# A two-layer state-space, attention and experts kernel: another order in the second norm, and routed experts from step 100 instead of 92

## What was changed

In the second norm, ScalarE waits for `inv`, takes one square root into a spare column, and then goes through the chunks with squares one ahead of the root. VectorE makes the sums of chunks 1, 2 and 3 between the variances and scalings instead of each right before those of its neighbour. The routed experts start at step 100 and end at step 180 (92 and 172 before); `routed_step`, which counts from there, moves with them.

```diff
-PAIRS_FROM, PAIR_STEPS = 92, 80
+PAIRS_FROM, PAIR_STEPS = 100, 80
 PAIRS_TO = PAIRS_FROM + PAIR_STEPS
...
+            sc.wait_ge(inv_ready, 1)
+
             def squares(g):
...
-            squares(0)
+            sc.activation(small[:, 28:29], inv, ACT.Sqrt)
             for g in range(TILES // TB):
-                if g + 1 < TILES // TB:
-                    squares(g + 1)
-                root(g)
+                squares(g)
+                if g:
+                    root(g - 1)
+            root(TILES // TB - 1)
...
             chunk_sums(0)
-            for g in range(TILES // TB):
-                if g + 1 < TILES // TB:
-                    chunk_sums(g + 1)
-                chunk_variance(g)
-                chunk_scaled(g)
+            chunk_sums(1)
+            chunk_variance(0)
+            chunk_sums(2)
+            chunk_variance(1)
+            chunk_scaled(0)
+            chunk_sums(3)
+            chunk_variance(2)
+            chunk_scaled(1)
+            chunk_scaled(2)
+            chunk_variance(3)
+            chunk_scaled(3)
```

## The program it belongs to

```python
x = L0_attn_x                                   # (2, 1024, 128)
xn = _layernorm(x)
x = x + _L0_attn_ref(xn, ...) + _L0_ffn_ref(xn, ...)   # state-space scan both ways; 8 experts, top 1, and a shared one
xn = _layernorm(x)                              # the second norm: (x - mean) / sqrt(var + 1e-5)
x = x + _L1_attn_ref(xn, ...) + _L1_ffn_ref(xn, ...)
return x

# _L1_attn_ref: 16 heads of 8, 1024 keys, with a table of relative biases
energy = einsum('bhqd,bhkd->bhqk', q, k) + bias[None]
att = softmax(energy / (sqrt(C) * temp))
out = einsum('bhqk,bhkd->bhqd', att, v) @ Wp + bp

# _L1_ffn_ref: 64 experts of inner width 88, top 8 for every token, and a shared one
routed = einsum('eth,te->th', vmap(mlp)(Wg, Wu, Wd), rw)
out = routed + mlp(x, Sg, Su, Sd)
```

## Baseline

| | us |
|---|---|
| median of 3 runs | 1162.42 (1160.68 to 1165.53) |
| the profiled execution, its own time | 1162.69 |
| its span in the profile | 1160.9 |
| TensorE busy | 946.7 (82%) |
| VectorE busy | 925.9 (80%) |
| ScalarE busy | 747.2 (64%) |
| GpSimd busy | 453.6 (39%) |

### Profiler output for the unedited kernel

The page is one execution under the profiler, slowest core; times in us unless marked ns, Lnnn a source line. Parts: engine busy times, 40 slices in busy tenths (PEclk is TensorE's granted clock), DMA queues, the critical chain, the costliest instruction groups (busy, mean ns, idle before and its releaser), DMA issues.

```text
span 1160.9 us, 19053 instructions
## 1 busy us (share of the span) xinstructions
PE 946.7 (82%) x5806; PEld 579.4 (50%) x5806; DVE 925.9 (80%) x1950; ACT 747.2 (64%) x1479; POOL 453.6 (39%) x505
## 2 busy tenths in 40 slices
PE   0845389999999886977788689899999998877776
PEld 0513278888888774543122155556666663212213
DVE  7389999999999954767899669866676668989942
ACT  0587868888888404420477556666666666778895
POOL 0239500000000601067777633334444435777770
PEclk9967689999999996987799889999999999989999
DMA  8800011211210210281296357667776762334231
GB/s 291 304 17 18 6 46 56 72 56 58 71 56 25 66 29 0 111 157 60 52 147 156 71 155 187 188 185 206 201 207 201 198 178 63 68 68 66 61 60 37
DMA packets 95021, 123.49 MB, mean 106 GB/s; under 512 B 17427, under 2 KB 69611, under 8 KB 94891
## 3 DMA queue, kind: packets, MB, share of 16 engines
q1 hardware_dynamic: 65421, 72.49, 21.8%
q0 software_dynamic: 18432, 44.07, 12.5%
q10 hardware_dynamic: 11070, 5.73, 5.6%
HBM read 79.49 MB, written 43.13 MB: 106 GB/s over the span
## 4 chain that ended last, share of the span: by engine, by line
PE 34%; DVE 34%; POOL 11%; ACT 10%; issue 9%; DMA 2%; SPq 1%; ACTq 0%; DVEq 0%; POOLq 0%
DVE arena L1325 11%; POOL d_xs L579 11%; DVE nmh L1520 7%; PE psum L902 6%; PE psum L1141 6%; ACT arena L660 5%; DVE arena L1328 5%; PE psum L1092 4%; PE psum L1152 3%; PE psum L1130 2%; PE psum L1048 2%; PE psum L1073 2%; PE psum L967 2%; PE psum L843 1%; DVE arena L1587 1%
## 5 line engine op out<-in xcount | busy, mean ns | idle before, releaser
L1520 DVE TENSOR_REDUCE nmh<-psum 128x1 f32<-128x512 f32 x512 | 329.1, 685 | 60.6 <-PE psum L1048 46.1
L660 ACT ACTIVATE arena<-arena,ABC 128x256 f32<-128x256 f32 x608 | 254.5, 497 | 47.7 <-PE psum L902 23.8
L902 PE MATMUL psum<-arena 128*128 128x256 f32 x1024 | 230.2, 384 | 15.9 <-DVE arena L1328 9.3
L902 PEld LDWEIGHTS psum<-arena 128*128 128x128 f32 x1024 | 194.7, 192 | 44.9 <-DVE arena L1328 13.7
L1325 DVE SCALAR_TENSOR_TENSOR arena<-arena,decay 128x512 f32<-128x512 f32 x302 | 212.8, 746 | 2.6 <-ACT arena L660 2.2
L579 POOL DMA_INDIRECT d_xs<-xsT,slots x128 | 124.7, 974 | 83.1 <-issue 83.1
L590 POOL DMA_INDIRECT arena<-d_ys,slots x128 | 123.3, 964 | 41.9 <-issue 38.1
L1048 PE MATMUL psum<-arena 51*128 51x512 bf16 x512 | 104.4, 400 | 38.9 <-DVE nmh L1520 36.5
L606 POOL DMA_DIRECT2D d_ys<-xsT x96 | 69.2, 721 | 142.5 <-ACT xsT L770 136.5
L563 POOL DMA_INDIRECT xnT<-d_y,slots x16 | 17.5, 1095 | 251.1 <-DMA d_y<-xsT 246.5
L1328 DVE TENSOR_SCALAR arena<-arena 128x512 f32<-128x512 f32 x304 | 115.5, 423 | 0.0
(11 more groups left out here) (253 smaller groups left out, 1535.9 us busy)
## 6 DMA issues: line engine op xcount, KB each, us to landing
arena<-in_w SPq DMA_DIRECT2D x192, 152.0 KB, 3.2
d_xs<-zeros SPq DMA_DIRECT2D x50, 256.0 KB, 2.1
arena<-d_xs POOLq DMA_DIRECT2D x96, 128.0 KB, 3.3
d_ys<-xsT POOLq DMA_DIRECT2D x96, 128.0 KB, 3.2
corner_p<-d_runs ACTq DMA_DIRECT2D x27, 192.0 KB, 6.6
w_gu<-in_w_gu SPq DMA_DIRECT2D x13, 256.0 KB, 2.6
up<-in_w_gu SPq DMA_DIRECT2D x12, 256.0 KB, 2.7
d_parts<-arena SPq DMA_DIRECT2D x6, 512.0 KB, 2.6
```

The lines of the kernel that those rows point to most:

```text
L660: last = sc.activation(of_state(w, c), both_ways(w, h), ACT.Copy, scale=ABC[:, 1, c:c + 1])
L902: last = pe.matmul(bank[5 + v % 2][:, 2 * h * P:2 * (h + 1) * P], diagC[:, c, :], of_state(w, c), start=(c == 0), stop=(c == CH - 1))
L1520: dve.tensor_reduce(nmh[:, n % 2, b * QT + q, a:a + 1], bank[(2, 3, 5)[u % 3]].rearrange("p (a n) -> p a n", a=1), X, ALU.max, negate=True ...
```

## Expected

The prediction took a chain from projection to transposes to bound the kernel where the norm acts. Gathers 1 us earlier, 4 us back behind the pairs and 1 us lost behind the loop gave -4 us: 1158.4 us, range 1152 to 1165.

## Timing with the edit

New time over old: 0.9913, so faster.

| | before | after |
|---|---|---|
| median, us | 1162.42 (1160.68 to 1165.53) | 1152.25 (1150.92 to 1153.96) |
| ratio after to before, 95% interval | | 0.9913 (0.9893 to 0.9932) |
| the profiled execution, its own time, us | 1162.69 | 1150.92 |
| its span, us | 1160.9 | 1149.1 |

10.2 us faster by the medians of five runs each. The profiled execution of after is its fastest, so the two profiles lie 11.8 us apart, somewhat more than the medians.

The account below looks back on a forecast made before the run.

Parts of the forecast that it names:

- What bounds the norm, and its gain: Second norm: sums follow the projection, table load lies in idle time; last scaling near 445 instead of 450.0, 5 us less.
- The added steps ahead of the pairs: Before the pairs: eight more attention steps cost 11.2 us, less TensorE's 7 us wait for scattered rows: 4 us later.
- about 1 for both: End of the pairs and the gathers: both about 1 us earlier, from 4 later and minus 5 of the norm.
- The steps that fall away behind the pairs: Behind the pairs: eight steps of 1.74 us fall away, 14 us, of which only 4 us come back.
- The mechanism I feared: Behind the pairs: in-order ScalarE reaches tile 13's scalings before their gathered rows and waits 10 us.
- The way to the other side: Tiles 13 to 15: waits for gathered rows, falling clock, ten late scalings; about 1169 us; slower by over 0.5% had 0.07.
- The tail: Behind the loop: ten scalings move there and cost 1 us.
- -1 - 4 + 1 = -4: Whole kernel: gathers 1 us earlier, 4 us back behind the pairs, 1 us for scalings behind the loop: 4 us faster.
- the outcome that I held likeliest: Whole kernel: time within 0.5% of the kernel before, chance 0.57; faster by over 0.5% had 0.36.
- that theory: Before the pairs: added steps pay by filling the wait; experts from step 108 about 3 to 5 us slower than full change.

## Review

### Why the direction was right and the gain was put too low

**What bounds the norm, and its gain.** The main cause of the measured 10.2 us is the change to the second norm: VectorE makes the sums of the next chunk where it had waited for ScalarE's root, and the root's table is loaded ahead. VectorE's waits for a root were four, 6.9 us together, and are two, 0.8 us. I forecast 5 us of it, all reaching the end. With the new norm alone the kernel took 1154.88 us beside 1160.8 for the kernel before, ratio 0.9947 (0.9927 to 0.9967): 6 us faster, all of it reaching the end, as forecast, and 1 more than forecast. From the projection's first matmul to the last scaling the kernel before took 22.65 us and the changed one 16.57. With the early root left out it took 18.00, so the order of the sums made 4.65 us, the early table load 1.43. The Trainium skill, page "ScalarE: Activation LUTs", section "What ACT_TABLE_LOAD costs", puts the load at 1283 ns with a drain of 1380 ns beside it; the traces agree with the first (1.28 us), and of a second part nearly as long they show nothing: without the early load VectorE stood 1.35 us at the first root, and the chain was 1.43 us longer in all.

**The added steps ahead of the pairs.** I put eight steps at 1.40 us, 11.2 us, less the 7 us that TensorE waited for scattered rows: 4 later. The wait did vanish, as forecast, but the eight steps took about 15 us: from the first scatter to the pairs it was 170.8 us with the norm alone and 178.4 with the full change, 7.6 more, with 7.29 of wait filled. The first eight hold the begin of a head (step 96) with its corner matmuls and turned maxima. With the experts from step 108 these same steps, 92 to 99, took 13.27 us, 2 more than forecast; in the full change, where they stand right ahead of the pairs and TensorE's granted clock fell to 0.90 on average, 17.12. In two other profiles with the experts from step 100 the clock held at 1.00 there, and they took 15.9, so the fall costs 1.2. Reductions in these steps (one of the 17 only touches the stretch), first with the experts from step 108, then in the full change:

```profile
650.70:663.97 13.27, 10.19 (x17) 1.00 0.48 92
```

```profile
650.53:667.65 17.12, 10.30 (x17) 0.90 0.39 71
```

The wait gave back more than its own 7 us. With the norm alone the clock stood at 0.50 around it (656 to 668), and the 80 steps with pairs, wait included, took 303.73 us; in the full change they took 294.20, 9.5 less. How much of that the clock makes wasn't measured apart. Norm alone, then full change:

```profile
652.29:956.02 303.73, 102.91 (x160) 0.98 0.68 184
```

```profile
667.65:961.85 294.20, 102.89 (x160) 0.99 0.69 188
```

With the norm's 6.8 us (0.7 of them there before the norm began) the pairs began 0.8 us earlier than before and sent their last rows 2.9 us earlier. The gathers began only 0.3 us earlier, as GpSimd waited 5.76 us for those rows to land instead of 3.15; why wasn't measured. I had said about 1 for both, so misses of opposite sign lie behind a number that is nearly right.

**The steps that fall away behind the pairs: the step that failed.** I counted 14 us for eight steps, and then took 10 back, because tile 13's scalings were to stand at step 259, only 79 behind the pairs, ahead of their gathered rows. That was a wrong index. By `routed_step` tile 12 stands at 259 and tile 13 at 268, 88 behind the pairs (84 before): the formula runs slower past step 256, so the shift moves the late tiles further from the pairs, not nearer. In the trace of after, the first two scalings of tile 13 run at 1114.4, its gathers are issued by about 1110 (112 of 128 at the pace of 162 us from 968.5 on), and ScalarE waits for gathered rows nowhere behind 1054. It waits 7.5 us in all (3.7 before), and the stretch from the first gather to the last reduction lost 14.1 us, 142.9 to 128.8, where I had 4. That 14.1 equals my 14 for eight steps is in part luck: the stretch lost ten steps. Counted from the step at which the pairs end, eight steps gave back 11.5 us (146.9 to 135.4), and 2.6 more had passed before the later first gather. These starts of ScalarE in the kernel after show where tile 13 stands: the last scaling in the loop is at 1132.31 and ten stand behind the loop, so the 14th from there backwards, at 1114.41, is scaling 104, tile 13's first:

```profile
1114.41 0.70 ACT L781 ACTIVATE arena<-arena,w 128x128 f32<-128x128 f32 x2
...
1132.31 0.39 ACT L781 ACTIVATE arena<-arena,w 128x128 f32<-128x128 f32 x1
```

**The mechanism I feared is real, only not in this change.** With the scalings and sums left eight steps earlier, where they stood before, ScalarE waited 20.8 us for gathered rows instead of 7.5, that same stretch took 142.9 us again, and the kernel took 1162.36 us beside 1160.8 for the kernel before, ratio 1.0009 (0.9995 to 1.0023): the norm's gain and the shift's were both lost. The shift pays only because `routed_step` counts from the pairs' end and moves along. The Trainium skill, page "PSUM — Partial Sum Buffer", section "Engine vs sequencer instructions", calls ScalarE's and VectorE's queues strict FIFO; this run agrees, as exponentials stood 15.85 us behind one scaling that had no rows:

```profile
961.68 1.11 ACT L752 ACTIVATE arena<-psum,small 128x1024 f32<-128x1024 f32 x1 [0.49 <-PE psum L1076]
978.64 0.69 ACT L781 ACTIVATE arena<-arena,w 128x128 f32<-128x128 f32 x2 [15.85 <-DMA arena<-d_ys,slots]
```

The way to the other side that I gave, about 1169 us, had no sum behind it; this kernel, the nearest to it that was run, stayed 7 us below.

**What left the stretch from the first gather to the last reduction.** VectorE was busy 130.0 of the 142.9 us before and 113.8 of 128.8 after, more than any other engine, so I take it to bound the stretch. All engines (length, then busy of PE, PEld, DVE, ACT, POOL, granted clock, DMA), then VectorE's reductions and sums of returned rows (busy, mean ns, idle before). Before:

```profile
968.75:1111.60 142.85, 112.44 (x793) 31.46 (x794) 129.96 (x251) 113.76 (x185) 108.41 (x114) 0.95 0.34 66
...
L1520 DVE TENSOR_REDUCE nmh<-psum 128x1 f32<-128x512 f32 x163 | 105.5, 685 | 11.4 <-PE psum L1056 5.6 <-PE psum L1048 4.3
L1587 DVE TENSOR_TENSOR arena<-arena 128x512 f32<-128x512 f32 (+2 forms) x36 | 16.7, 463 | 0.8 <-ACT arena L778 0.8
L1590 DVE TENSOR_TENSOR resid<-resid,arena 128x128 f32<-128x128 f32 x12 | 3.4, 286 | 0.0
```

After:

```profile
968.50:1097.30 128.80, 99.12 (x696) 27.56 (x696) 113.80 (x219) 100.73 (x163) 97.97 (x102) 0.95 0.36 66
...
L1529 DVE TENSOR_REDUCE nmh<-psum 128x1 f32<-128x512 f32 x143 | 92.5, 685 | 13.6 <-PE psum L1051 6.7 <-PE psum L1059 5.6
L1596 DVE TENSOR_TENSOR arena<-arena 128x512 f32<-128x512 f32 (+2 forms) x33 | 15.4, 466 | 0.7 <-ACT arena L781 0.7
...
L1599 DVE TENSOR_TENSOR resid<-resid,arena 128x128 f32<-128x128 f32 x10 | 2.8, 280 | 0.0
```

16.2 us of work left: 13.0 are 20 reductions (163 to 143), 16 of them of the eight steps and 4 run ahead of the later first gather, 1.9 are sums of returned rows that moved behind the last reduction, the rest is one head's small work. Holding further sums back, with the new norm alone, took VectorE's work there down by 2.6 us and the stretch from 144.7 to 141.1, but at a clock of 0.95 instead of 0.92, and the kernel's time stayed at 1155.19 against 1154.88. So neither that VectorE alone bounds the stretch is shown, nor that moving the sums pays.

**The tail.** I put 1 us for ten scalings behind the loop; it was 2.6 from the last exponential to the end: behind the last matmuls' additions stood the last sums of three tiles, one scaled in the loop and two waiting for the ten, 3.7 us of VectorE in place of 1.1.

**Sum.** Forecast -1 - 4 + 1 = -4; measured in the profiles -0.3 at the first gather, -14.1 to the last reduction, +2.5 behind it: -11.8, by the medians -10.2. The norm alone makes 6 of it; the shift alone made 2.6 (1158.02 us beside 1160.8, ratio 0.9978, 0.9967 to 0.9989), and 4 by difference beside the new norm, which isn't parted from 2.6 by the intervals. I had made the shift a draw and missed its part. The measured 1152.25 us lies only 0.25 us inside the range of 1152 to 1165, and two of its five runs lie below it, so that the range held is luck; the outcome that I held likeliest, within 0.5%, did not come. That the shift pays only by filling the wait has fallen, too: eight steps more, with no wait left to fill, gave 1148.33 us, ratio 0.9895 (0.9875 to 0.9915), not the 4 us loss of that theory. That this is still faster than the full change isn't shown by the times.

### What to carry to other kernels

Before taking back a gain because some work "now comes too early", print the schedule of both versions item by item, and set each item's step beside the time at which its data land: one index off took 10 us out of this forecast. An engine that waits for the root of one chunk should have the sums of the next in front of it; and where work is placed by a step number, moving one stage means moving what depends on its output with it.

### What the runs showed of the hardware that was not expected

The same kernel's executions differ with the granted clock more than one expects of a mean in the third digit. The full change without the early root ran in 1146.87 and 1147.07 us at a mean clock of 0.939, and in 1153.2, 1154.49 and 1155.88 at 0.933, 0.932 and 0.932: 6 to 9 us, nearly as much as the whole change. Not every kernel's runs line up so: with the experts from step 108 the fastest of four, 1147.72 us, had 0.932, the others 0.935 to 0.939. Part of it can be seen in one stretch, from the norm's last scaling to the first scatter, with nearly the same work: 46.00 us at a clock of 0.87 in the profile of the full change, 41.90 at 0.97 in that without the early root. The full change first:

```profile
443.20:489.20 46.00, 42.35 (x176) 24.98 (x176) 30.70 (x158) 20.17 (x29) 4.56 (x2) 0.87 0.22 80
```

```profile
443.40:485.30 41.90, 38.21 (x178) 21.89 (x176) 30.83 (x157) 20.16 (x29) 4.52 (x2) 0.97 0.24 88
```

A single profile is therefore read by stretches with their own clock, not by its end.
